# Graph convolution with residual and layer norm: loads moved to SyncE, a gated start, normalization moved to VectorE

## The edit

The small tables of indices and weights are loaded on 96 partitions, with the last two groups loaded apart, instead of 98 partitions. The loads of weights go out from ScalarE's queue at the start, ScalarE makes their high parts, and each consumer waits only for its own weight, where before TensorE and ScalarE waited once for all. The loads of edge features and of sources in the loop go from ScalarE's queue to SyncE's, where they are interleaved with the writes that fill `acc`: 24 first, then 15 behind each group's loads. `bo2` and the row of ones that TensorE multiplies for the output bias grow from 2 to 128 partitions (the added rows of `bo2` are zero). In the second stage TensorE does both transposes of a group before the products of an earlier group; the instruction that capped the exponential and added 0.5 goes (ScalarE's logarithm adds 0.5, VectorE's existing maximum is preceded by a cap at 40 in the same instruction); the four normalizing instructions of a group go from GpSimd to VectorE, five groups behind; GpSimd keeps the root; ScalarE keeps the four squares. The first loads of x for the second stage are issued in the order in which their buffers come free.

```diff
-AHEAD = 21
+AHEAD = 20
+FIRST_CLEARS = 24
+CLEARS_A_STEP = 15
 LOG2 = 0.6931471805599453
-EXP_MAX = 2.0 ** 57
+LN_MAX = 40.0
...
-        ones = sb("ones", [2, P])
-        ones_r = sb("ones_r", [2, P], F32R)
+        ones = sb("ones", [P, P])
+        ones_r = sb("ones_r", [P, P], F32R)
...
+        bo2 = sb("bo2", [P, D])
...
-        MRING, DEPTH, NRING = 4, 3, 4
+        MRING, DEPTH, NRING = 4, 4, 3
...
+            def load_attr(n):
+                g, u = group(n), n % ARING
+                wait(sp, at_ps, n - ARING + 1)
+                for k in range(2):
+                    sp.dma_start(attr[0:g.p, u, :, k, :], rows_of(t["edge_attr_64"], g).rearrange("(p r) a -> p r a", r=R)).then_inc(attr_in[u], 16)
+            def load_src(n):
+                g, u = group(n), n % SRING
+                wait(sp, same_ready, (n - SRING + 1) * R)
+                sp.dma_start(srcb[:, u, 0:g.rows], rows_of(t["src"], g).partition_broadcast(P)).then_inc(srcb_in[u], 16)
...
+            sp.dma_start(dst_i[0:MAIN, :], t["dst"][0:MAIN * ROWS].rearrange("(g e) -> g e", e=ROWS)).then_inc(dst_in, 16)
+            sp.wait_ge(last_zero, 3)
...
+            load_attr(1)
+            load_src(0)
...
+            def clear_to(count):
+                nonlocal clears
+                for c in range(clears, min(count, CLEARS)):
+                    sp.dma_start(acc[c * CLEAR * P:(c + 1) * CLEAR * P, :].rearrange("(p k) d -> p (k d)", k=CLEAR), fill[:, 0:CLEAR].rearrange("p k d -> p (k d)")).then_inc(cleared, 16)
+                clears = max(clears, min(count, CLEARS))
+            clear_to(FIRST_CLEARS)
...
+            for n in range(2, G + 1):
+                if n < G:
+                    load_attr(n)
+                load_src(n - 1)
+                clear_to(FIRST_CLEARS + (n - 1) * CLEARS_A_STEP)
...
-            for n in range(XRING):
-                fetch_x(group(n))
+            for n in range(G - XRING, G):
+                fetch_x(group(n % XRING))
...
-            def norm(g):
+            def root(g):
                 u = g.n % DEPTH
                 pool.wait_ge(square_sb, g.n + 1)
                 pool.tensor_scalar(veps[0:g.p, u], square[0:g.p, u], 1.0 / D, EPS, ALU.mult, ALU.add).then_inc(veps_sb, 1)
                 pool.wait_ge(veps_sb, g.n + 1)
+                wait(pool, norm_sb, g.n - DEPTH + 1)
                 pool.tensor_tensor(rstd[0:g.p, u], veps[0:g.p, u], neg_half[0:g.p], ALU.pow).then_inc(rstd_sb, 1)
-                pool.wait_ge(rstd_sb, g.n + 1)
-                wait(pool, stored[g.n % NRING], g.n // NRING * 16)
-                for r in range(R):
-                    last = pool.tensor_scalar(normed[0:g.p, g.n % NRING, r], res[0:g.p, u, r], neg_mean[0:g.p, u, r:r + 1],
-                                              rstd[0:g.p, u, r:r + 1], ALU.add, ALU.mult)
-                last.then_inc(norm_sb, 1)
-            run((norm, 0))
+            for n in range(G):
+                root(group(n))
...
-            pe.wait_ge(const_made, 1)
...
-            run((turn2(0), 0), (out2(0), 2), (turn2(1), 0), (out2(1), 2))
+            run((turn2(0), 0), (turn2(1), 0), (out2(0), 2), (out2(1), 2))
...
+            for w, name, got in ((w_in, "L0_gnn_W_in2f", w_in_in), (wf2, "L0_gnn_Wf2", wf2_in), (wo1, "L0_gnn_Wo1", wo1_in), (wo2, "L0_gnn_Wo2", wo2_in)):
+                act.dma_start(w[:], t[name].rearrange("(h p) n -> p h n", p=P)).then_inc(got, 16)
...
+            def weights():
+                for w, wh, got, count, done in ((w_in, w_in_h, w_in_in, 16, w_in_cast), (wf2, wf2_h, wf2_in, 16, wf2_cast),
+                                                (wo1, wo1_h, wo1_in, 16, wo1_cast), (wo2, wo2_h, wo2_in, 32, wo2_cast)):
+                    act.wait_ge(got, count)
+                    act.activation(wh[:], w[:], ACT.Copy).then_inc(done, 1)
...
-                (loga(1), 1), (x_high(1), 1), (keep_h(1), 2), (m_high(1), 3), (a_high, 0), (msg_high(0), 2), (load_src, 0))
+                (loga(1), 1), (x_high(1), 1), (keep_h(1), 2), (m_high(1), 3), (a_high, 0), (msg_high(0), 2), before={1: weights})
...
-                act.wait_ge(cap2, g.n + 1)
+                act.wait_ge(exp2, g.n + 1)
                 z = grown[g.par][:].rearrange("m h n -> m (h n)")
-                act.activation(z, z, ACT.Ln).then_inc(ln2, 1)
+                act.activation(z, z, ACT.Ln, bias=half[:]).then_inc(ln2, 1)
...
-            dve.memset(dst_i[:], 0).then_inc(dve_own, 1)
-            dve.memset(src_i[:], 0).then_inc(dve_own, 1)
-            dve.memset(wgt_f[:], 0.0).then_inc(dve_own, 1)
-            dve.wait_ge(dve_own, 3)
-            dve.sem_inc(rows_zero, 1)
...
-                (ssp_low(1), 1), (compare, 2))
+                (ssp_low(1), 1), (compare, 2), before={1: first_weights, 2: tables, 3: second_weights})
...
-            def cap_2(g):
-                dve.wait_ge(exp2, g.n + 1)
-                z = grown[g.par][:].rearrange("m h n -> m (h n)")
-                dve.tensor_scalar(z, z, EXP_MAX, 0.5, ALU.min, ALU.add).then_inc(cap2, 1)
...
-                dve.tensor_tensor(ssp2[g.par][:].rearrange("m h n -> m (h n)"), pair[g.par][:].rearrange("m h n -> m (h n)"),
-                                  grown[g.par][:].rearrange("m h n -> m (h n)"), ALU.max).then_inc(ssp2_sb, 1)
+                dve.scalar_tensor_tensor(out=ssp2[g.par][:].rearrange("m h n -> m (h n)"), in0=grown[g.par][:].rearrange("m h n -> m (h n)"), scalar=LN_MAX,
+                                         in1=pair[g.par][:].rearrange("m h n -> m (h n)"), op0=ALU.min, op1=ALU.max).then_inc(ssp2_sb, 1)
...
-            run((cap_2, 0), (ssp2_low, 1), (softplus_2, 0), (residual, 2))
...
+            def norm(g):
+                u = g.n % DEPTH
+                dve.wait_ge(rstd_sb, g.n + 1)
+                wait(dve, stored[g.n % NRING], g.n // NRING * 16)
+                for r in range(R):
+                    last = dve.tensor_scalar(normed[0:g.p, g.n % NRING, r], res[0:g.p, u, r], neg_mean[0:g.p, u, r:r + 1],
+                                             rstd[0:g.p, u, r:r + 1], ALU.add, ALU.mult)
+                last.then_inc(norm_sb, 1)
+            run((ssp2_low, 1), (norm, 5), (softplus_2, 0), (residual, 2))
```

More of the change, by code:

```diff
@@ L86, in build, with run @@
     TAIL = E - (G - 1) * ROWS
+    MAIN = G - G % 16
+    assert 0 < G - MAIN <= 2
     def group(n):
         return Group(n, n % 2, n // 2 + 1, ROWS if n < G - 1 else TAIL)
-    def run(*stages, start=0):
-        for s in range(start, G + max(lag for _, lag in stages)):
+    def run(*stages, before={}):
+        for s in range(G + max(lag for _, lag in stages)):
+            if s in before:
+                before[s]()
             for stage, lag in stages:
@@ L136, in build @@
         dst_t = sb("dst_t", [P, R, G], I32)
+        dst_last, src_last = (sb(n, [P, G - MAIN, R], I32) for n in ("dst_last", "src_last"))
+        wgt_last = sb("wgt_last", [P, G - MAIN, R])
         spare_i = sb("spare_i", [P, 1], I32)
@@ L235, in rows_of, with last_of @@
             return ap[bass.ds(g.n * ROWS, g.rows)]
+        def last_of(ap):
+            for k in range(G - MAIN):
+                rows = ROWS if MAIN + k < G - 1 else TAIL
+                yield k, rows // R, ap[(MAIN + k) * ROWS:(MAIN + k) * ROWS + rows].rearrange("(p r) -> p r", r=R)
         def col(table, r, g):
@@ L252, in _ @@
[L252 to L260, removed]
@@ new lines, in load_src @@
+            def load_src(n):
+                g, u = group(n), n % SRING
+                wait(sp, same_ready, (n - SRING + 1) * R)
+                sp.dma_start(srcb[:, u, 0:g.rows], rows_of(t["src"], g).partition_broadcast(P)).then_inc(srcb_in[u], 16)
+            flat = t["edge_weight1"].rearrange("e a -> (e a)")
+            sp.dma_start(dst_i[0:MAIN, :], t["dst"][0:MAIN * ROWS].rearrange("(g e) -> g e", e=ROWS)).then_inc(dst_in, 16)
+            sp.wait_ge(last_zero, 3)
+            for k, p, rows in last_of(t["dst"]):
+                sp.dma_start(dst_last[0:p, k], rows).then_inc(dst_last_in, 16)
@@ new lines, in _ @@
+            sp.dma_start(bo1[:], t["L0_gnn_bo1"].partition_broadcast(P)).then_inc(bo1_in, 16)
+            load_attr(0)
+            sp.dma_start(src_i[0:MAIN, :], t["src"][0:MAIN * ROWS].rearrange("(g e) -> g e", e=ROWS)).then_inc(rows_in, 16)
+            sp.dma_start(wgt_f[0:MAIN, :], flat[0:MAIN * ROWS].rearrange("(g e) -> g e", e=ROWS)).then_inc(rows_in, 16)
+            for dest, ap in ((src_last, t["src"]), (wgt_last, flat)):
+                for k, p, rows in last_of(ap):
+                    sp.dma_start(dest[0:p, k], rows).then_inc(last_in, 16)
@@ L373, in _, with filter_bias @@
             pe.wait_ge(made, 6)
-            for k, (rows, arrived, count, done) in enumerate(((dst_f, dst_cast, 1, dst_ps), (src_f, rows_cast, 1, tab_ps), (wgt_f, rows_in, 16 * 4, tab_ps))):
+            for b, rows, arrived, count, done in ((5, dst_f, dst_cast, 1, dst_ps), (6, src_f, rows_cast, 1, tab_ps), (7, wgt_f, rows_in, 16 * 2, tab_ps)):
```

(96 more changed lines are left out.)

88 lines of the change are left out of this document (38 added, 50 removed).

## The program it belongs to

```python
def ssp(x):
    return jax.nn.softplus(x) - LOG2
h = x @ W_in2f
Wij = ssp(rbf @ Wf1 + bf1) @ Wf2 + bf2
Wij = Wij * dist_cut
x_ij = h[idx_j] * Wij                      # idx_j = dst
m = jax.ops.segment_sum(x_ij, idx_i, num_segments=n_atoms)   # idx_i = src
m = ssp(m @ Wo1 + bo1) @ Wo2 + bo2
x = _layernorm(x + (x + m))                # over the 256 features, eps 1e-5
```

## Baseline

| what | value |
|---|---|
| median time of 3 runs | 2085.95 us (2079.63 to 2088.7) |
| profiled execution | 2090.3 us, span 2088.5 us |
| TensorE matmul busy | 1886.3 us, 90% |
| VectorE busy | 1637.4 us, 78% |
| ScalarE busy | 1550.2 us, 74% |
| GpSimd busy | 1535.3 us, 74% |
| mean granted TensorE clock | 0.98 |
| DMA | 363.33 MB, mean 174 GB/s |

### One profiled run, no edit

The page is one execution under the profiler, slowest core; times in us unless marked ns, Lnnn a source line. Parts: engine busy times, 40 slices in busy tenths (PEclk is TensorE's granted clock), DMA queues, the critical chain, the costliest instruction groups (busy, mean ns, idle before and its releaser), DMA issues. The chain is left out here.

```text
span 2088.5 us, 37484 instructions
## 1 busy us (share of the span) xinstructions
PE 1886.3 (90%) x11780; PEld 1606.7 (77%) x11780; DVE 1637.4 (78%) x3663; ACT 1550.2 (74%) x3137; POOL 1535.3 (74%) x1384
## 2 busy tenths in 40 slices
PE   1899999999999999999999898895999999999997
PEld 1788888888888888888887787784777777777775
DVE  2788888888888888888888877783677777777774
ACT  0777888778787787887787776672777777777775
POOL 5422788888888888888888888763677777777776
PEclk9999999999999999999999999996999999999997
DMA  6999566666666666666666666664577777777762
GB/s 204 388 396 388 106 113 120 118 118 112 112 118 119 118 116 109 117 119 117 119 112 112 120 110 119 105 151 98 192 255 254 248 251 253 252 248 253 255 241 104
DMA packets 265299, 363.33 MB, mean 174 GB/s; under 512 B 125848, under 2 KB 177261, under 8 KB 265104
## 3 DMA queue, kind: packets, MB, share of 16 engines
q0 software_dynamic: 75136, 102.45, 29.6%
q1 hardware_dynamic: 72724, 207.27, 28.1%
q10 hardware_dynamic: 117244, 51.22, 10.5%
HBM read 206.71 MB, written 154.12 MB: 173 GB/s over the span
## 5 line engine op out<-in xcount | busy, mean ns | idle before, releaser
L333 POOL DMA_INDIRECT acc<-sums,src_ix x392 | 652.0, 1663 | 142.0 <-issue 111.3
L320 POOL DMA_INDIRECT xg<-in_x,dst_t x392 | 414.7, 1058 | 226.9 <-PE pair L403 106.8
L363 POOL TENSOR_SCALAR sums<-sums,neg_mean,rstd 128x256 f32<-128x256 f32 x392 | 349.1, 904 | 10.2
L478 PE MATMUL pair<-m_h,same 128*128 128x256 f32 (+1 forms) x980 | 253.6, 295 | 50.9 <-ACT sums L607 50.9
L719 DVE SCALAR_TENSOR_TENSOR same<-srcb,src_t,later 128x512 fp32r<-128x512 int32 (+3 forms) x392 | 289.9, 800 | 0.0
L509 PE MATMUL pair<-wo_h,ssp_h 128*128 128x256 f32 (+1 forms) x784 | 264.8, 338 | 0.0
L755 DVE SCALAR_TENSOR_TENSOR m_l<-pair,wgt_t,m_h 128x256 fp32r<-128x256 f32 x392 | 171.7, 480 | 107.2 <-ACT m_h L600 107.2
L478 PEld LDWEIGHTS pair<-m_h,same 128*128 128x128 f32 (+1 forms) x980 | 183.9, 188 | 89.0 <-issue 86.6
L478 PE MATMUL pair<-m_l,same 128*128 128x256 f32 (+1 forms) x980 | 238.3, 279 | 0.0
L392 PE MATMUL pair<-wo_h,msg_h 128*128 128x256 f32 (+1 forms) x784 | 229.8, 293 | 3.3 <-DVE m_l L755 2.8
L509 PE MATMUL pair<-wo_h,ssp_l 128*128 128x256 f32 (+1 forms) x784 | 224.5, 286 | 0.0
(11 more groups left out here) (105 smaller groups left out, 5375.3 us busy)
## 6 DMA issues: line engine op xcount, KB each, us to landing
acc<-fill SPq DMA_DIRECT2D x195, 256.0 KB
xg<-in_x SPq DMA_DIRECT2D x97, 512.0 KB, 4.3
sums<-acc SPq DMA_DIRECT2D x97, 512.0 KB, 4.2
out<-sums SPq DMA_DIRECT2D x97, 512.0 KB, 2.9
attr<-in_edge_attr ACTq DMA_DIRECT2D x194, 128.0 KB, 4.6
srcb<-in_src ACTq DMA_DIRECT2D x97, 256.0 KB, 4.3
xg<-in_x,dst_t POOLq DMA_INDIRECT x392, 3.7
acc<-sums,src_ix POOLq DMA_INDIRECT x392
```

The source lines that it names most:

```text
L320: pool.indirect_dma_start(xg[0:g.p, g.xs, r], None, t["x"], bass.IndirectOffsetOnAxis(ap=dst_t[0:g.p, r, g.n:g.n + 1], axis=0)).then_inc(x ...
L333: pool.indirect_dma_start(acc, bass.IndirectOffsetOnAxis(ap=src_ix[g.slot][0:g.p, r:r + 1], axis=0), sums[0:g.p, g.slot, r], None, compute ...
L363: last = pool.tensor_scalar(normed[0:g.p, g.n % NRING, r], res[0:g.p, u, r], neg_mean[0:g.p, u, r:r + 1], rstd[0:g.p, u, r:r + 1], ALU.add ...
L478: last = pe.matmul(o, same[0:g.p, g.par, FROM[a] + b - a, 0:g.p], m[0:g.p, a], start=a == 0 and m is m_h, stop=a == b and m is m_l)
```

## On the chip

The kernel now needs 5.4% less time.

The changed kernel takes 1974.8 us (median of 4, 1973.56 to 1975.6) where the kernel before takes 2087.3 us on the same chips: ratio 0.9463, 95% interval 0.9433 to 0.9494. It is about 112 us faster. The forecast was 1963 us, range 1925 to 2015.

The account below looks back on a forecast made before the run. GpSimd was taken to bound the first stage, and a ring of waits to set the second's period, opened by the new order. 2086 - 75 (second stage) - 45 (first) - 3 (turn) = 1963 us, range 1925 to 2015.

Parts of the forecast that it names:

- The ring: Second stage: second transpose waits behind products needing VectorE's low part, next exponential waits for it; 0.48 us a group visible wait.
- The bias product: Second stage, TensorE: on two partitions it takes 379 ns against 295; without that TensorE falls below 5.5 us a group.
- The size of the second stage's gain: Second stage: period falls from 6.28 to 5.5 us a group, 98 x 0.75 = 75 us saved.
- VectorE's own sum: Second stage: VectorE loses 0.70 us, gains four normalizations at 0.25 to 0.35 us each; 4.6 becomes 4.9 to 5.3 us.
- the margin: Second stage: allowance for hand-overs within the expected 5.5 us a group, with VectorE put at 4.9 to 5.3 us.
- The first stage: GpSimd bounds it, 1185 of 1230 us; it gains only from the table filled sooner and few waits, 45 us.
- Its wait for ScalarE's copy: First stage: TensorE loses 45.9 us at L478 to ScalarE's copy, which lost 40.7 us to load issue; those loads leave ScalarE.
- TensorE's start: First stage: TensorE really begins only at 50 to 60 us; separate gates should bring that to about 25 us.
- The forecast's way to a slower kernel: First stage: edge loads behind 15 large writes, table 90 us later; normalization stretches VectorE past 7 us; about 2230 us, slower 0.04.
- The turn between the stages: Between first and second stage: 3 us saved.
- The move of the normalization: Second stage: four normalizations go to VectorE, estimated at 0.25 to 0.35 us each.

## Review

### Why the time was forecast rightly, and two of its terms were not

The main cause: the second stage fell from 613.2 to 493.2 us between its first and last transpose, 120.0 us less, and that is more than the kernel gained as a whole, 112 us by the medians and 117 us between the two profiled spans; the first stage ended 8 us later. Two parts of the change are both needed for it. With TensorE's old order put back alone, the kernel took 2036 us instead of 1975; with the bias product on 2 partitions put back alone, it took 2040 us. Each undoing costs over half of the gain, and the two can't be added, as each leaves a limit of its own: 5.69 us a step by the chain through the old order, 5.73 us by TensorE, which is then busy 340.00 of 340 us. With both, in the kernel before, the slow bias products lay inside the chain and lengthened it by 0.60 us, to the 6.32 us measured. VectorE also lost an instruction of 0.70 us a group, the cap on the exponential; no run puts it back. Added to VectorE's 5.05 us it would make 5.75 us, by estimate, so it may be a third part without which the gain is halved.

**The ring, rightly forecast.** In the second stage, the prediction said, the second transpose of a group stood behind products that waited for VectorE's low part, while the next exponential waited for the transpose, and the new order, both transposes ahead of those products, opens this. With the old order put back, an exponential, a high part, a low part, half of a group's products and four transposes followed one another, and a step took 5.69 us where 5.6 to 5.7 had been worked out from their lengths. With the new order VectorE's work alone filled the step, 397.30 of 400 us.

**The bias product, rightly suspected, and priced too low.** It was said that a 2-partition product takes 379 ns where a wide one takes 295, and that TensorE falls below 5.5 us a group if that goes. It fell much further: in the steady second stage TensorE was busy 388.41 of 420 us before and 347.51 of 400 after, or, by steps of 6.32 and 5.08 us, 5.8 and 4.4 us a group. Products of one kind start 0.12 us apart; around the narrow one 0.21, 0.31 and 0.23 us passed. Seven products from one bias product to the next took 1.22 us before (1802.34 to 1803.56 us) and 0.81 us after (1700.87 to 1701.68 us), and there are four such runs a group. The Trainium skill, "TensorEngine Tiling (Array Packing)", section "Key Properties", says that a change of the tiling mode drains TensorE. The gaps on both sides of the 2-partition product agree with that; the traces show the gaps and don't show the mode.

**The size of the second stage's gain, the term that was too small.** 75 us were forecast, at 5.5 us a step with a margin for hand-overs; 120 us were measured, at 5.08 us. VectorE's own sum had been put at 4.9 to 5.3 us and is 5.05; four normalizations start 0.345 us apart (1.38 us for four), within the 0.25 to 0.35 us each that had been estimated. What was wrong was the margin: with the ring open, its steps work on groups one to five apart, so the hand-overs are hidden, and VectorE stood idle for only 2.70 of 400 us.

**The first stage, the step that failed.** It was to end 45 us sooner, since GpSimd bounds it, would begin its additions sooner and would lose a few waits; it ended 8 us later. That GpSimd bounds it was right: with the loads put back on ScalarE's queue, which brings 41.8 us of TensorE's waits back, the kernel was 37 us faster and not slower. The additions also began 21 us sooner. But from first to last addition GpSimd took 1249.4 us instead of 1220.1. The forecast took the gaps in GpSimd's chain as fixed. The gaps between a gather and the next addition grew by 45.3 us, from 32.6 to 77.9 us. The additions themselves took 13 us more, the gathers 27 us less though there are four more of them, and the other gaps 2 us less.

These gaps are waits for landings. A group's first addition must wait until all of the group before have landed. Where the loads of sources and edge features go out within 2 us of a group's last addition, that one landed 5.8 us after its start, otherwise 4.1 us (80 and 17 groups of the changed kernel; 5.5 and 4.1 us before), and the next group's first addition started about 1.1 us after the gather instead of 0.3 us. Loads and last addition were this near in 80 of 97 groups, against 22 before.

Why so often: the loads go out once in TensorE's step, as its work frees their buffers. Its wait for ScalarE's copy fell as forecast, from 45.9 to 2.4 us in all, and the step from 13.71 to 13.09 us (mean from 210 to 610 us). GpSimd's step takes 12.4 us on average in groups that are not near, in both kernels. Before, the loads so came 1.3 us later in GpSimd's cycle with each group, and passed the last addition within two to four groups. Now they come only 0.7 us later, and a late landing costs GpSimd about as much (1.1 instead of 0.3 us): its step became 13.03 us, and the loads stayed beside the last addition for 36 groups in a row, from 213 to 668 us. TensorE ran out of gathers only then; those waits, 90.7 us in all, are a sequel and not the start of it. Two runs with another moment or pace fit this. With the loads from the same queue, at the same pace of TensorE but at another moment of its step, 17 groups were near, the gaps were 32.1 us, first to last addition 1221.1 us, and the kernel took 1948 us. With ScalarE held up by idle copies TensorE's step was 14.17 us, 26 groups were near, and the gaps were 40.6 us; the kernel still took 1967 us, as its gathers took 30 us longer in all than in the changed kernel. That the loads stay because the late landing makes up the difference of the steps is worked out from these numbers; why the moved loads passed the last addition at the same pace of TensorE stays open.

**TensorE's start, rightly forecast, and what then set the first addition.** TensorE was to begin at about 25 us instead of 50 to 60; it was busy 7.16 of the ten microseconds from 10 to 20 us. GpSimd's first addition, however, then waited 18.37 us for the filling of the table, which landed at 195.2 us instead of 212.2. So the filling, and not TensorE, set the moment of the first addition. The forecast's way to a slower kernel was that the loads would stand behind 15 large writes each and hold the early steps back, and that the table would be ready 90 us later. Three early steps of TensorE did take about 16 us, where its steps before took 13.7 and where with the loads on ScalarE's queue one did; the table was ready 17 us sooner.

The profile shows a part of the start that the prediction didn't price:

```profile
14.04 0.43 DVE L655 CAST sums<-sums 128x512 f32<-128x512 int32 x1 [11.50 <-DMA sums<-in_dst]
...
3.49 0.42 DVE L698 CAST sums<-sums 96x512 f32<-96x512 int32 x1 [2.50 <-DMA sums<-in_dst]
```

The first conversion of a table waited 11.50 us for its load before and 2.50 us after. The load of 98 rows had gone out as 97 and 1, the load now has 96. The Trainium skill, "DMA: Bandwidth & Descriptors", section "Why a DMA increments its semaphore by 16 and not by 1", says that such a load uses the largest number of engines up to 16 that divides its outer size, so one for 97 and 16 for 96. Both waits agree with it; which engines moved the rows is not shown.

**The turn between the stages, a small miss.** A saving of 3 us was counted for it; from the last addition to the first transpose it took 6.8 us before and 6.7 us after.

**The move of the normalization, not seen as a loss.** The four normalizing instructions of a group were priced rightly as work on VectorE, and the move was not compared with leaving them on GpSimd. With them back there the kernel took 1957 us, 18 us less: ScalarE, busy 340.00 of 340 us, then sets a step of 4.84 us, and VectorE is at 80%.

So the total came out 12 us off because a gain 45 us too small in one stage met a gain about 53 us too large in the other. That they nearly cancelled was luck.

### What to carry to other kernels

When one engine's wait is removed, ask what its shorter step then meets: here it came within 0.7 us of another engine's, and loads that had drifted through that engine's cycle stayed at its worst place. Issuing a load as early as its buffer allows is not always best; a wait that sends it at another moment of the step was worth 23 us by the ratios and 27 us by the medians. And look at the starts of the instructions around a narrow matrix product, not at its own length, before it is called cheap.

### What the hardware showed beyond expectation

A 2-partition product among 128-partition ones cost 0.41 us in a run of seven products that otherwise takes 0.81 us, while its own row shows only 379 against 308 ns. Taking work from VectorE and giving it to an idle GpSimd, whose instruction is twice as long (799 against 407 ns), still shortened the step from 5.08 to 4.84 us. The last of a group's four accumulating DMAs landed 5.8 us after its start where plain loads went out within 2 us of it, and 4.1 us otherwise. Adding 1.2 us a step of idle copies to ScalarE left the kernel's ratio within the changed kernel's interval, and a gather's time on GpSimd rose from 980 to 1073 ns with it, back to the 1079 ns of the kernel before, for a reason that stays open.
